# An attention and feed-forward layer: both halves of a tile's exponentials in one DMA transpose

**Profile.** One profiled execution on the slowest core, in us unless ns is written; L12 is line 12 of the kernel. 1 busy time (PEld: TensorE's weight loads), 2 busy tenths in 40 slices (PEclk: granted clock), 3 DMA queues, 4 the chain that ended last, 5 costly groups with the idle time before them and its releaser, 6 DMA issues.

```text
span 2165.1 us, 46607 instructions
## 1 busy us (share of the span) xinstructions
PE 2126.3 (98%) x13032; PEld 1147.2 (53%) x13032; DVE 1800.7 (83%) x3950; ACT 1598.0 (74%) x2295; POOL 1193.2 (55%) x635
## 2 busy tenths in 40 slices
PE   6999999999999999999999999999999999999899
PEld 3455555555555555555555555555555555555465
DVE  7788778878888888888888888988888888788776
ACT  5777777777777777777777777777777777777544
POOL 3555555555565555555565555555555555569500
PEclk9999999999999999999999999999999999999999
DMA  6988887888988887888888888888887888888511
GB/s 163 182 163 163 151 162 158 158 154 160 158 163 157 157 166 154 161 158 167 154 163 161 158 156 161 161 162 157 162 158 154 157 155 163 155 153 158 93 40 39
DMA packets 1197342, 328.86 MB, mean 152 GB/s; under 512 B 1120688, under 2 KB 1196784, under 8 KB 1197296
## 3 DMA queue, kind: packets, MB, share of 16 engines
q1 hardware_dynamic: 1193152, 324.10, 78.8%
q10 hardware_dynamic: 4144, 4.19, 0.6%
HBM read 49.28 MB, written 4.26 MB: 25 GB/s over the span
## 4 chain that ended last, share of the span: by engine, by line
PE 92%; DVE 3%; POOL 2%; issue 1%; ACT 1%; SPq 1%; DMA 1%; DVEq 0%; ACTq 0%; POOLq 0%
PE o_ps L571 29%; PE s_ps L555 29%; PE u_ps L533 14%; PE u_ps L545 8%; PE u_ps L583 4%; PE o_ps L583 4%; PE s_ps L628 3%; POOL p_hl L477 1%; PE o_ps L749 1%; PE u_ps L749 1%; DVE mx L1135 0%; ACT prob L787 0%; DVE cst L1002 0%; DVE stage L1335 0%; DMA pT<-p_hl 0%
## 5 line engine op out<-in xcount | busy, mean ns | idle before, releaser
L477 POOL TENSOR_TENSOR p_hl<-prob,p_hl 128x1024 f16<-128x1024 f32 x512 | 1090.8, 2131 | 816.3 <-ACT p_hl L796 816.3
L787 ACT ACTIVATE prob<-s_ps,nbias,cst 128x1024 f32<-128x1024 f32 x512 | 617.0, 1205 | 425.6 <-DVE nbias L1137 425.0
L1135 DVE TENSOR_REDUCE mx<-s_ps 128x1 f32<-128x1024 f32 x512 | 625.5, 1222 | 258.3 <-PE s_ps L555 251.5
L555 PE MATMUL s_ps<-kT,qT 128*128 128x512 f16 x3072 | 749.1, 380 | 7.4 <-ACT prob L787 7.2
L571 PE MATMUL o_ps<-pT,v 128*128 128x512 f16 x3072 | 746.8, 379 | 2.5 <-DVE qT L1117 1.4
L796 ACT CAST p_hl<-prob 128x1024 f16<-128x1024 f32 x512 | 535.5, 1046 | 45.2 <-ACT prob L787 1.8
L571 PEld LDWEIGHTS o_ps<-pT,v 128*128 128x128 f16 x3072 | 300.7, 98 | 367.0 <-issue 7.0
L555 PEld LDWEIGHTS s_ps<-kT,qT 128*128 128x128 f16 x3072 | 295.5, 98 | 315.3 <-ACT prob L787 7.7
L533 PE MATMUL u_ps<-xnT,w_hl 128*128 (+1 forms) x1518 | 370.2, 380 | 6.3 <-DVE acc L1162 4.9
L533 PEld LDWEIGHTS u_ps<-xnT,w_hl 128*128 128x128 f16 x1518 | 147.0, 98 | 188.4 <-issue 7.7
L545 PEld LDWEIGHTS u_ps<-w_hl,xnT 128*128 (+1 forms) x3048 | 180.9, 98 | 30.0
(11 more groups left out here) (115 smaller groups left out, 1624.9 us busy)
## 6 DMA issues: line engine op xcount, KB each, us to landing
w_raw<-w_qkv SPq DMA_DIRECT2D x132, 192.0 KB, 2.8
pT<-p_hl SPq DMA_TRANSPOSE x1024, 3.3
wo_raw<-w_out SPq DMA_DIRECT2D x64, 128.0 KB, 2.7
stage<-rows SPq DMA_DIRECT2D x64, 128.0 KB, 4.3
out<-acc SPq DMA_DIRECT2D x8, 512.0 KB, 3.0
acc<-x ACTq DMA_DIRECT2D x1, 2944.0 KB, 12.9
rows<-cst SPq DMA_DIRECT2D x64, 1.0 KB, 3.6
xnT<-stage SPq DMA_TRANSPOSE x47, 2.4
```

The source lines that it names most:

```text
L477: nc.gpsimd.tensor_tensor(p_hl[:, i, LO, :], prob[:, i, :], p_hl[:, i, HI, :], ALU.subtract).then_inc(p_lo, 1)
L555: last = nc.tensor.matmul(s_ps[i % 2][:, half * CH:(half + 1) * CH], qT[:, par, a, c * CH + i * P:c * CH + (i + 1) * P], kT[:, par, b, hal ...
L787: nc.scalar.activation(prob[:, i, :], s_ps[i % 2][:, :], ACT.Exp, bias=nbias[:, c:c + 1], scale=col(EXP_SC + head_par), accum_out=rsum[:, ...
L1135: nc.vector.reduce_max(mx[:, c:c + 1], s_ps[i % 2][:, :], X).then_inc(s_max, 1)
```

**Timings so far.**

| what | value |
| --- | --- |
| time, median of 3 runs | 2165.44 us (2165.02 to 2168.04) |
| the profiled execution's own time / its span | 2166.9 us / 2165.1 us |
| PE busy | 2126.3 us (98%) |
| DVE busy | 1800.7 us (83%) |
| ACT busy | 1598.0 us (74%) |
| POOL busy | 1193.2 us (55%) |
| DMA queue q1, share of 16 engines | 78.8% |
| chain that ended last, PE's share | 92% |
| granted TensorE clock (mean, share of full speed) | 0.997 |

**Computes.**

```python
x = x + attn(layernorm(x), w_qkv, w_out)      # x: (4, 1024, 256) f32
x = x + ffn(layernorm(x), w1, w2, w3)
# attn, per sequence and head (16 heads of 128):
logits = q @ k.T / sqrt(128)                  # 1024 x 1024
combined = softmax(logits) @ v                # 1024 x 128
# ffn: sigmoid(x @ q(w1).T) * (x @ q(w2).T) @ q(w3).T, q() gives -1, 0, 1
```

**Modification.** The two transposes of a tile become one over both halves (2048 columns in, 16 blocks of 128 keys out). It waits for the low half, and for the end of the chunk's last product on the pT buffer where the high half waited for that of part 2. Both writers of p_hl and the products wait on one semaphore per tile; part 0 of the products now waits for both halves of all four tiles, and the wait inside part 2 is gone.

```diff
--- before.py
+++ after.py
@@ -118,6 +118,8 @@
 
         xn_hl = stage[:, 6144 - 8 * P:6144 - 4 * P].bitcast(F16).rearrange("p (c n) -> p c n", c=2)
         sum_spread = xn[:, :, :].rearrange("p c d -> p (c d)")
+        p_both = p_hl[:, :, :, :].rearrange("p c a s -> p c (a s)")
+        pT_all = pT[:, :, :, :, :].rearrange("p c a t q -> p c (a t) q")
         xnT_all = xnT[:, :, :, :].rearrange("p a k n -> p (a k) n")
 
         ones = xn[0:2, 0, 0:P]
@@ -186,10 +188,9 @@
         s_done, s_max, s_bias, s_exp = sem("s_done"), sem("s_max"), sem("s_bias"), sem("s_exp")
 
         p_hi, p_lo = sem("p_hi"), sem("p_lo")
-        hi_in = [sem(f"hi_in{i}") for i in range(CT)]
-        lo_in = [sem(f"lo_in{i}") for i in range(CT)]
-
-        pv_hi, pv_done = sem("pv_hi"), sem("pv_done")
+        turned_in = [sem(f"turned_in{i}") for i in range(CT)]
+
+        pv_done = sem("pv_done")
         rl_set, rlm_set = sem("rl_set"), sem("rlm_set")
         o_hi, o_lo = sem("o_hi"), sem("o_lo")
 
@@ -294,13 +295,10 @@
             def raw_wo(par, h):
                 sp.dma_start(wo_raw[:, par, :], woh_v[:, h, :]).then_inc(raw_in[par], 16)
 
-            def turn_high(c_par, i):
-                sp.dma_start_transpose(out=pT[:, c_par, HI, :, i * P:(i + 1) * P],
-                                       in_=p_hl[:, i, HI, :]).then_inc(hi_in[i], 16)
-
-            def turn_low(c_par, i):
-                sp.dma_start_transpose(out=pT[:, c_par, LO, :, i * P:(i + 1) * P],
-                                       in_=p_hl[:, i, LO, :]).then_inc(lo_in[i], 16)
+            def turn_both(c_par, i):
+
+                sp.dma_start_transpose(out=pT_all[:, c_par, :, i * P:(i + 1) * P],
+                                       in_=p_both[:, i, :]).then_inc(turned_in[i], 16)
 
             def values_out(place, columns, landed):
                 n = columns.stop - columns.start
@@ -318,10 +316,8 @@
             raw_load(0, 2)
             raw_wo(0, 0)
             for i in range(CT):
-                sp.wait_ge(p_hi, i + 1)
-                turn_high(0, i)
                 sp.wait_ge(p_lo, i + 1)
-                turn_low(0, i)
+                turn_both(0, i)
                 if i == 0:
                     sp.wait_ge(w_max, 1)
                     values_out(rows_of(0, 2), both(W_MAX, 0), max_out[0])
@@ -371,14 +367,9 @@
                         pvs, tiles = sp.compute_val(g), sp.compute_val(4 * g + 5 + i)
                         sp.wait_ge(ident_set, 1)
                         if not (first and r == 0):
-                            sp.wait_ge(pv_hi, pvs)
-                        sp.wait_ge(p_hi, tiles)
-                        turn_high((r + 1) % 2, i)
-                        sp.wait_ge(ident_set, 1)
-                        if not (first and r == 0):
                             sp.wait_ge(pv_done, pvs)
                         sp.wait_ge(p_lo, tiles)
-                        turn_low((r + 1) % 2, i)
+                        turn_both((r + 1) % 2, i)
                         if r == BODY - 1 and i >= 1:
                             for c, tile in norm_tiles(it, norms)[i - 1:i]:
                                 turn_rows(it, c, tile)
@@ -472,7 +463,7 @@
             def low(i, k, turned):
 
                 if turned is not None:
-                    gp.wait_ge(lo_in[i], turned)
+                    gp.wait_ge(turned_in[i], turned)
                 gp.wait_ge(p_hi, k + 1)
                 nc.gpsimd.tensor_tensor(p_hl[:, i, LO, :], prob[:, i, :], p_hl[:, i, HI, :],
                                         ALU.subtract).then_inc(p_lo, 1)
@@ -564,14 +555,9 @@
                     a, b, t = PV[m]
                     if m == 0:
                         for i in range(CT):
-                            pe.wait_ge(hi_in[i], 16 * chunk + 16)
-                    if m == len(PV_HI):
-                        for i in range(CT):
-                            pe.wait_ge(lo_in[i], 16 * chunk + 16)
+                            pe.wait_ge(turned_in[i], 16 * chunk + 16)
                     mm = nc.tensor.matmul(o_ps[c_par][:, :], v[:, par, a, t * P:(t + 1) * P], pT[:, c_par, b, t, :],
                                           start=m == 0, stop=m == len(PV) - 1)
-                    if m == len(PV_HI) - 1:
-                        mm.then_inc(pv_hi, 1)
                     if m == len(PV) - 1:
                         mm.then_inc(pv_done, 1)
 
@@ -791,7 +777,7 @@
             def p_high(i, k, turns):
 
                 if turns is not None:
-                    act.wait_ge(hi_in[i], turns)
+                    act.wait_ge(turned_in[i], turns)
                 act.wait_ge(s_exp, k + 1)
                 nc.scalar.copy(p_hl[:, i, HI, :], prob[:, i, :]).then_inc(p_hi, 1)
```

**Outcome.** Change in run time: +0.21%.

The changed kernel took 2170.43 us (median of 13 runs, 2167.64 to 2172.52) against 2165.44 us (13 runs, 2163.87 to 2168.69). The ratio is 1.0021, 95% interval 1.0014 to 1.0028: 5 us slower between the medians, a small loss but one beyond the scatter. The span of the profiled execution went from 2165.1 to 2168.9 us.

The account below looks back on a forecast made before the run. TensorE, busy for 98% of the span, was taken to bound the kernel, so only later landings of pT could count. 1 to 2 us at the start and about 1 us for tight chunks gave 2168 us, range 2162 to 2195.

Parts of the forecast that it names:

- TensorE bounds the kernel, so nothing is gained: Whole kernel: TensorE busy for 98% of the span, so fewer issues, waits and semaphores on SyncE, ScalarE and GpSimd shorten nothing.
- The other new wait, for a chunk's last product: Transpose into pT: waiting for the last product instead of part 2 costs nothing; it ends before GpSimd's next first tile.
- A double transpose lands after 4.5 us: Transpose queue: a single one lands 3.3 us after issue; the double one adds 1.23 us, giving 4.5 us.
- the 1.5 us of the other estimate: Transpose queue: if the transfer itself, not its issue, sets the pace, 1.5 us is added and the double lands after 4.8.
- the 32 stalls of 0.3 us: Part 0 of the products: with landing after 4.8 us, one chunk in four, 32 in all, stalls 0.3 us: 10 us.
- One chunk in four is tight, with 4.47 us from the issue to the products: Fourth tile to part 0: the tighter case leaves 4.47 us from issue, a chunk later 5.3; one chunk in four tight.
- The tight case just fits: Tight chunks: a double transpose landing after 4.5 us just fits the 4.47 us left before part 0.
- 1 to 2 us at the start: First chunks, where no slack has built up: the change adds 1 to 2 us.
- the sum took two chunks from the middle for all 128: Whole kernel: slack read from two neighbouring chunks, 4.47 and 5.3 us, plus additions for the start and tight chunks: 2168 us.
- its term of about 1 us for tight chunks that miss by little: Tight chunks: those that miss by little add about 1 us in all.

**Why the prediction was right in time and wrong about the place.**

**Main cause.** The change makes the first products of a chunk wait for GpSimd's low halves, in a transfer that lands after 4.3 us. That wait alone brings a loss without any change of the transposes: with TensorE's first products made to wait for both halves the kernel was 1.0009 times as long (1.0001 to 1.0018), with the high half's transpose held back until GpSimd had the low half 1.0016 (1.0007 to 1.0024); all of the change measured 1.0021. And with GpSimd's work on each tile made 1.2 us longer, TensorE waited 58.2 us for pT with the one transpose and 2.7 with two, and the kernel with the one took 31.5 us more.

**Where it costs.** From GpSimd's end on a chunk's fourth tile to the first products there are 5.33 or 4.55 us in most chunks of the middle, where the 4.5 us of a double transpose fit, but 1.0 to 3.8 us in four of the last five chunks, where GpSimd also works on the feed-forward weights without a gap. With the change in the first three and last seven chunks alone the kernel was already 1.0018 times as long (1.0009 to 1.0026). But with it undone in the first four and last seven chunks it was still 1.0014 (1.0003 to 1.0025), and with it undone in the last seven alone 1.0006 (0.9998 to 1.0015). So the ends are enough for nearly the whole loss, the middle is not free, and the shares do not add up.

**What the waits turned into.** In the last seven chunks, which took 2.9 of the 3.8 us between the two traces, TensorE waited 7.1 us for pT instead of 0.9, but only 2.0 us for the exponentials instead of 7.2, and idled as long as before (9.9 and 9.7 us). The 2.9 us are there because the same 517 matmuls kept it busy for 92.6 us instead of 89.8, at a granted clock of 0.95 instead of 0.97. One stretch at the lower level comes with the longest of these waits for pT, 3.2 us. That the wait brings it is not shown: with two transposes in the last seven chunks a wait of 2.7 us at the same place had none.

**TensorE bounds the kernel, so nothing is gained: right.** It is busy for 98% before and after, and between chunks 2 and 120 the changed kernel fell behind by 0.4 us only. Half the number of transposes, 512 waits of TensorE less and fewer semaphores bought nothing that shows. The other new wait, for a chunk's last product, was put at nothing, rightly: SyncE waited for it once, 1.2 us.

**A double transpose lands after 4.5 us: right,** it was 4.3 (median). The addition over a single one, 3.0 us alone and 3.3 in the mix, is 1.0 to 1.3 us, the time of one issue (1.23), and not the 1.5 us of the other estimate, which went by the queue's busy share, so the 32 stalls of 0.3 us that hung on that did not come. The page DMA: Bandwidth & Descriptors of the Trainium skill ("Anatomy of one DMA") has a fixed part of about 2.0 us and a variable one by bytes, for another kind of queue; these runs agree in form, as twice the bytes took 1.4 times as long (4.3 us against 3.0).

**One chunk in four is tight, with 4.47 us from the issue to the products: too many.** It was 15 of 117, about one in eight; their 4.55 us from GpSimd's end are those 4.47 from the issue.

**The tight case just fits: right in the median, but a margin of 0.2 us is no margin.** Now and then a landing comes late. In the three traces with the double transpose in the middle (the changed kernel, and the two with it undone in the last chunks or in both ends), chunk 35's fourth tile landed after 4.7 us in each and chunk 57's after 5.0 to 5.5; the middle then cost 0.4, 0.7 and 2.0 us, for which the prediction had about 1 us. In the kernel before, the high half of a fourth tile takes up to 5.3 us there too, and TensorE had no wait for pT.

**1 to 2 us at the start: about right, with some luck.** TensorE waited 5.8 us for pT in the first 100 us instead of 0.2, but a wait of 3.4 us for VectorE shrank to 1.4 and the clock stayed up (1.00 granted between 50 and 100 us, 0.93 before), so 0.5 us were left (1.0 in the two other traces with double transposes at the start).

**The step that failed: the sum took two chunks from the middle for all 128.** It has no term for the last chunks, where the distance is 1.0 to 3.8 us in four of five, and the change in the first three and last seven chunks alone cost 1.0018. And against its term of about 1 us for tight chunks that miss by little stand some 3 us that the kernel with the change in the middle alone lost (ratio 1.0014, with a wide interval). The busy row of GpSimd in the kernel before shows 9 tenths in one slice near its end and mostly 5 or 6 elsewhere; that was the place to measure the same distance once more. The predicted 2168 us, 2.6 above the kernel before, was near the 5.0 us that came because the missing terms are small, not because the sum was complete.

**What stays open.** What each part is worth in the time: the intervals are as wide as the terms, and the last chunks vary from run to run by several us, also for the reason below. Whether wait or size weighs more was not separated either. The granted clock adds to the scatter: executions of the kernel before with a mean clock of 0.996 took 2168.8 us (mean of 18), those with 0.998 2165.7 (12). Executions with 0.998 alone took 2169.5 us with the change (8), 2169.7 with it in the ends only (7), 2169.7 with the products waiting for both halves (4), 2170.2 with the high half held back (2), 2168.7 with it undone in both ends (3) and 2167.4 undone in the last seven chunks (6). So a lower clock is not what makes the changed kernel slower on the whole, and in this view the wait alone costs as much as the change. It was sorted out afterwards, from few executions, and is a hint and no proof.

**What to carry to other kernels.**

When two transfers with different sources are merged, the earlier one inherits the later one's source. Take the distance from that source's end to the first reader in every stage, above all where the source has other work (prologue, last rounds), and compare it with the landing time of the merged transfer plus 0.2 us. A merge can be expected to pay only if the queue or the issuing engine was on the path; here each had 1% of the chain that ended last. And do not take the sum of new waits for lost time: see which old waits they replace, and what the clock did.

**What the runs showed of the hardware that was not expected.**

VectorE can stand still over several GpSimd instructions that run back to back. In the kernel before, in the last round, GpSimd:

```profile
2014.22 2.13 POOL L477 TENSOR_TENSOR p_hl<-prob,p_hl 128x1024 f16<-128x1024 f32 x1
2016.31 1.64 POOL L454 TENSOR_TENSOR w3q<-w3q,stage 128x768 f16<-128x768 f16 x1
2017.90 2.13 POOL L477 TENSOR_TENSOR p_hl<-prob,p_hl 128x1024 f16<-128x1024 f32 x1
```

and VectorE:

```profile
2013.49 6.56 DVE L1002 TENSOR_SCALAR cst<-cst 128x2 f32<-128x2 f32 x1
2013.56 6.49 DVE L950 TENSOR_SCALAR ln_y<-ln_y,ln_t 128x1 f32<-128x1 f32 x1
2013.68 6.37 DVE L1150 RECIPROCAL rl<-rsum 128x4 f32<-128x4 f32 x1
2020.13 0.23 DVE L1152 TENSOR_SCALAR rlm<-rl,cst 128x5 f32<-128x5 f32 x1
```

An instruction on two elements a partition, 0.15 us elsewhere, lasts 6.56 us and ends at 2020.05, as GpSimd falls idle at 2020.03. In the kernel with the change undone in the first four and last seven chunks the same thing happened at another instruction, from 2015.58 to 2022.14, with GpSimd idle from 2022.11. TensorE then waits for the exponentials (7.2 us in the kernel before, 2.0 in the changed one), which is one reason why the end of this kernel varies. The same shows in the kernel before with half of each low half computed twice in chunks 5 to 120 (1.2 us more on GpSimd per tile), which took 2350.51 us, some 184 more: VectorE's busy time rose from 1800.7 to 2068.1 us with the same 3950 instructions, and single groups grew fourfold. Lines of VectorE before:

```profile
L1127 DVE SCALAR_TENSOR_TENSOR wo_hl<-wo_raw,cst,wo_hl 128x256 f16<-128x256 f32 x64 | 41.8, 652 | 0.0
L1152 DVE TENSOR_SCALAR rlm<-rl,cst 128x5 f32<-128x5 f32 x128 | 35.0, 273 | 4.5
```

and with the longer GpSimd work:

```profile
L1156 DVE TENSOR_SCALAR rlm<-rl,cst 128x5 f32<-128x5 f32 x128 | 141.6, 1106 | 4.6
...
L1131 DVE SCALAR_TENSOR_TENSOR wo_hl<-wo_raw,cst,wo_hl 128x256 f16<-128x256 f32 x64 | 101.9, 1592 | 0.0
```

The maxima, which read PSUM, did not grow (1222 ns before, 1216 then). How much of the 184 us is VectorE's and how much the longer GpSimd work itself (GpSimd had 40% of the chain that ended last there, 2% before) was not separated. The page SBUF — State Buffer of the Trainium skill ("Who interferes with whom") describes a port pair that VectorE's two-input and two-port instructions share with GpSimd, held for a whole instruction. These traces agree with it in that the scalar operation on 128x5 (273 to 1106 ns) and the two-input one on wo_raw and wo_hl (652 to 1592 ns) grew and the maxima did not; a two-input one on w_raw and w_hl grew little (1529 to 1663 ns). Here the wait reached over three GpSimd instructions in a row. That the cause is this port was not tested by itself.
